# Attention queries masked straight from PSUM on two engines, the row maxima laid out in two halves for 64-row matmuls

**Profiler page.** How to read it: one execution, slowest core, us unless ns; L and a number is a source line. 1 busy time by engine, 2 the same in 40 slices (tenths; PEclk the granted TensorE clock), 3 DMA queues, 4 the chain that set the end, 5 groups by cost and what they waited for, 6 DMA issues and landing times.

```text
span 11511.0 us, 233714 instructions
## 1 busy us (share of the span) xinstructions
PE 9741.0 (85%) x92418; PEld 7723.3 (67%) x92418; DVE 7835.8 (68%) x11721; ACT 6868.7 (60%) x9665; POOL 3141.7 (27%) x1551
## 2 busy tenths in 40 slices
PE   5888888888888888888888888888888888888887
PEld 4666666666666666666666666666666666666666
DVE  5677676676766766767667677676676766766665
ACT  4556665566655666556666556665566655666555
POOL 1223232232222322223223232232232322322223
PEclk8999999999999999999999999999999999999998
DMA  2101111011111111110111101111011111111100
GB/s 43 36 21 23 36 37 36 21 23 36 37 36 28 16 37 37 36 30 13 37 37 37 36 18 27 36 37 36 21 23 36 37 36 25 19 37 37 36 21 22
DMA packets 1695783, 354.73 MB, mean 31 GB/s; under 512 B 1626000, under 2 KB 1629072, under 8 KB 1694608
## 3 DMA queue, kind: packets, MB, share of 16 engines
q1 hardware_dynamic: 1620880, 204.08, 10.9%
q10 hardware_dynamic: 73728, 134.25, 3.1%
HBM read 136.80 MB, written 134.22 MB: 24 GB/s over the span
## 4 chain that ended last, share of the span: by engine, by line
issue 37%; PE 27%; POOL 13%; DVE 11%; ACT 9%; SPq 2%; DMA 1%; ACTq 1%; POOLq 0%; DVEq 0%
POOL pr L1460 7%; PE large L730 6%; PE large L804 4%; PE large L573 2%; PE large L657 2%; PE large L721 2%; PE large L661 2%; ACT ks L948 1%; PE large L677 1%; DVE g L1339 1%; PE small L701 1%; DVE qm L1288 1%; PE large L734 1%; PE large L584 1%; DMA gfo<-x 1%
## 5 line engine op out<-in xcount | busy, mean ns | idle before, releaser
L1460 POOL TENSOR_TENSOR pr<-pr 128x1024 bf16<-128x1024 f32 x1024 | 2017.9, 1971 | 6302.1 <-ACT pr L1013 6283.1
L730 PE MATMUL large<-qm,ks 128*128 128x256 f32 x8192 | 2887.3, 454 | 91.2 <-issue 84.0
L1013 ACT ACTIVATE pr<-large 128x1024 f32<-128x1024 f32 x1024 | 1048.5, 1024 | 1180.3 <-PE large L734 1167.8
L677 PE MATMUL large<-ks,qm 128*128 128x128 bf16 x8192 | 736.8, 258 | 958.4 <-ACT qm L960 601.1
L730 PEld LDWEIGHTS large<-qm,ks 128*128 128x128 f32 x8192 | 1433.4, 219 | 106.1 <-issue 105.9
L1271 DVE TENSOR_REDUCE mx<-large 128x16 f32<-128x1024 f32 x1024 | 1205.7, 1219 | 344.0 <-PE large L677 331.9
L734 PEld LDWEIGHTS large<-mt,pick 128*128 128x128 bf16 x8192 | 870.0, 106 | 738.1 <-issue 183.4
L677 PEld LDWEIGHTS large<-ks,qm 128*128 128x128 bf16 x8192 | 638.7, 116 | 989.9 <-issue 988.2
L1288 DVE TENSOR_SCALAR qm<-qs,head 64x512 f32<-64x512 f32 x1024 | 812.1, 831 | 694.1 <-PE large L734 560.5
L734 PE MATMUL large<-mt,pick 128*128 128x128 bf16 x8192 | 1209.4, 232 | 0.0
L573 PE MATMUL large<-qp,conv_w 128*128 128x512 bf16 x4608 | 1043.3, 380 | 14.7 <-DVE qp L1192 14.7
(11 more groups left out here) (140 smaller groups left out, 18514.5 us busy)
## 6 DMA issues: line engine op xcount, KB each, us to landing
gfo<-x SPq DMA_DIRECT2D x512, 256.0 KB, 3.9
out<-planes ACTq DMA_DIRECT2D x512, 256.0 KB, 2.2
vt<-vs SPq DMA_DIRECT2D x2048, 32.0 KB, 2.9
qm<-pos_t SPq DMA_DIRECT2D x16, 64.0 KB
ks<-c_eye SPq DMA_DIRECT2D x16, 32.0 KB
xt<-L_conv_W SPq DMA_DIRECT2D x2, 144.0 KB
inv_h<-c_inv_h SPq DMA_DIRECT2D x1, 128.0 KB
w_p<-proj_t SPq DMA_DIRECT2D x8, 2.0 KB
```

The lines of the kernel that those rows point to most:

```text
L677: last = nc.tensor.matmul(p[:, (2 * a + hp) * 128:(2 * a + hp + 1) * 128], q_hi, k_hi, start=True, stop=True)
L730: nc.tensor.matmul(o, ks[:, u % 2, 4 * s + a, :], qm[:, u % 2, 4 * s + a, :], start=True, stop=False)
L1013: act(pr[:, s, :, :], slots.get("st", 2 * u + s)[:, :].rearrange("p (a n) -> p a n", a=4), ACT.Exp)\
L1460: eng.tensor_tensor(w.bitcast(bf16)[:, 0::2], w, w.bitcast(bf16)[:, 1::2], ALU.subtract)\
```

**Old kernel.**

- time, median of 3: 11496.23 us (11473.46 to 11506.94)
- profiled execution: time / span: 11512.85 us / 11511.0 us
- PE busy: 9741.0 us (85%)
- DVE busy: 7835.8 us (68%)
- ACT busy: 6868.7 us (60%)
- POOL busy: 3141.7 us (27%)
- mean granted TensorE clock: 0.925
- PE idle ahead of the score matmuls (L677), 512 units: 958.4 us, of it 601.1 us until ScalarE's maskings (L960) ended
- idle of all engines ahead of what reads or writes `qm`: until DVE L1278 / DVE L1288: 227.9 us / 128.4 us
- DVE masking L1288, one: min / median / max: 378 / 474 / 2719 ns
- DVE idle ahead of its maskings: 694.1 us, of it 560.5 us until a `pick` matmul (L734) ended
- chain of waits: issue / PE / POOL / DVE / ACT: 37% / 27% / 13% / 11% / 9%

**Reference program.**

```python
xw = x1.reshape(b, hb, WIN, wb, WIN, half).transpose(0, 1, 3, 2, 4, 5)   # 8x8 windows, 64 tokens
xw = xw.reshape(b * hb * wb, WIN * WIN, half)                            # half = 32
qkv = jnp.einsum('bnc,dc->bnd', xw, w_qkv) + b_qkv
q, k, v = jnp.split(qkv, 3, axis=-1)          # 4 heads of 8 channels
q = q * hc ** (-0.5)
sim = jnp.einsum('bhic,bhjc->bhij', q, k) + pos_emb
attn = jax.nn.softmax(sim, axis=-1)
out = jnp.einsum('bhij,bhjc->bhic', attn, v)
```

**Modification.**

- `qs` is gone. Both engines mask the queries straight from the projection's PSUM slot: `q * (head * scale) + head * b_q`, with the columns `q_scale` and `q_bias` made once.
- VectorE takes the rest of the values first (`value_rest`, now behind ScalarE's value copy instead of its keys), then its two maskings.
- ScalarE's two maskings wait for VectorE's two, and their signal (`act_qm`) frees the PSUM slot that VectorE's values (`dve_v`) freed before.
- The row maxima lie in a 128-column tile, one half in columns 0 to 15, the other in 64 to 79; the transposed tile `mt` is 128 rows high.
- `weights` runs its four f32 matmuls first and then eight `pick` matmuls of 64 rows, in turn from the upper and lower half of the array and into two PSUM banks. Before, it ran two of 128 rows behind each f32 matmul.

```diff
         group = sb("group", [128, 128])
-        pick = sb("pick", [128, 4 * PAIRS * TOK], bf16)
+        pick = sb("pick", [128, 2 * PAIRS * TOK], bf16)
         head = sb("head", [2 * CA, HEADS])
...
         half_pi = sb("half_pi", [128, 1])
+        q_scale = sb("q_scale", [2 * CA, HEADS])
+        q_bias = sb("q_bias", [2 * CA, HEADS])
         conv_step = sb("conv_step", [128, 1])
...
         o2 = y[:, 0, 0:PAIRS * 2 * CA]
-        qs = sb("qs", [2 * CA, PAIRS * TOK])
         vs = sb("vs", [128, 2, 2, 4 * 2 * CA], bf16)
...
         vt = sb("vt", [128, 2, 2, PAIRS, 2, VW], bf16)
-        mx = sb("mx", [128, 2, 4 * PAIRS])
+        mx = sb("mx", [128, 2, 128])
         mt = sb("mt", [128, 2, 128], bf16)
...
                     if nxt and g == 0:
-                        job("qkv", 0, dve_v, 1, 1)
+                        job("qkv", 0, act_qm, 1, 1)
                     if g >= 1:
...
                         scores(0, 1)
-                        job("qkv", 1, dve_v, 2, 1)
+                        job("qkv", 1, act_qm, 2, 1)
                     if nxt and g == 4:
...
                     if u + 2 < UNITS:
-                        job("qkv", u + 2, dve_v, u + 3)
+                        job("qkv", u + 2, act_qm, u + 3)
                     if u + 2 < UNITS:
...
                     eng.wait_ge(dve_mx.sem, dve_mx.now(img, 2 * u + 2))
-                    nc.tensor.transpose(p[0:4 * PAIRS, 0:128], mx[:, u % 2, :], ident[:, :]).then_inc(pe_mt.sem, 1)
+                    nc.tensor.transpose(p[:, 0:128], mx[:, u % 2, :], ident[:, :]).then_inc(pe_mt.sem, 1)
 
...
                     for a in range(4):
-                        o = p[:, a * 256:(a + 1) * 256]
-                        nc.tensor.matmul(o, ks[:, u % 2, 4 * s + a, :], qm[:, u % 2, 4 * s + a, :],
-                                         start=True, stop=False)
+                        nc.tensor.matmul(p[:, a * 256:(a + 1) * 256], ks[:, u % 2, 4 * s + a, :],
+                                         qm[:, u % 2, 4 * s + a, :], start=a % 2 == 0, stop=False,
+                                         skip_group_check=True)
+                    for odd in range(2):
                         for hp in range(2):
-                            m = 2 * (2 * (4 * s + a) + hp)
-                            last = nc.tensor.matmul(o[:, hp * 128:(hp + 1) * 128], pick[:, m * TOK:(m + 2) * TOK],
-                                                    mt[:, u % 2, :], start=False, stop=hp == 1)
+                            m = 8 * s + 4 * odd + 2 * hp
+                            for bank in range(2):
+                                c = 512 * bank + 256 * odd + 128 * hp
+                                rows = slice(64 * bank, 64 * bank + 64)
+                                last = nc.tensor.matmul(p[:, c:c + 128], pick[rows, m * TOK:(m + 2) * TOK],
+                                                        mt[rows, u % 2, :], start=False, stop=(odd, hp) == (1, 1),
+                                                        skip_group_check=True)
                     last.then_inc(pe_st.sem, 1)
...
                             keys(0, img, 1)
-                            queries(0, img)
+                            queries(0, img, nxt)
                         if nxt and g == 3:
-                            queries(1, img)
+                            queries(1, img, nxt)
                         if g == 4 * hf:
...
                     eng.wait_ge(pe_qkv.sem, pe_qkv.now(img, u + 1))
-                    if u >= 1:
-
-                        eng.wait_ge(dve_qm.sem, dve_qm.now(img, u))
                     p = slots.get("qkv", u, nxt)
-                    act(tokens(qs[:, :].rearrange("p (n t) -> p n t", n=PAIRS)), windows(p[0:64, 0:512]),
-                        ACT.Identity, bias=b_q[0:64, :], scale=HC ** -0.5)
                     if u >= 2:
...
 
-                def queries(u, img):
+                def queries(u, img, nxt):
 
...
                         eng.wait_ge(pe_st.sem, pe_st.now(img, 2 * u - 2))
-                    eng.wait_ge(act_qv.sem, act_qv.now(img, u + 1))
-                    q = qs[:, :].rearrange("p (n t) -> p n t", n=PAIRS)
+                    eng.wait_ge(dve_qm.sem, dve_qm.now(img, u + 1))
+                    q = windows(slots.get("qkv", u, nxt)[0:64, 0:512])
                     for h in range(2, HEADS):
-                        last = act(qm[0:64, u % 2, :, h * TOK:(h + 1) * TOK], q, ACT.Copy, scale=head[:, h:h + 1])
+                        last = act(tokens(qm[0:64, u % 2, :, h * TOK:(h + 1) * TOK]), q, ACT.Identity,
+                                   bias=q_bias[:, h:h + 1], scale=q_scale[:, h:h + 1])
                     last.then_inc(act_qm.sem, 1)
...
                     eng.wait_ge(pe_mt.sem, pe_mt.now(img, u + 1))
-                    act(mt[0:4 * PAIRS, u % 2, :], slots.get("mt", u, nxt)[0:4 * PAIRS, 0:128], ACT.Copy,
+                    act(mt[:, u % 2, :], slots.get("mt", u, nxt)[:, 0:128], ACT.Copy,
                         scale=-1.0).then_inc(act_mt.sem, 1)
...
                         if u + 2 < UNITS:
-                            queries(u + 2, i)
+                            queries(u + 2, i, 0)
                         if u + 2 == UNITS:
...
             v.tensor_reduce(st[:, 1:2], taps_in, AX.XY, ALU.add, apply_absolute_value=True).then_inc(setup_dve, 1)
+            eng.wait_ge(setup_dve, 3)
+            v.tensor_scalar(q_scale[:, :], head[:, :], HC ** -0.5, None, ALU.mult).then_inc(setup_dve, 1)
+            v.tensor_scalar(q_bias[:, :], head[:, :], b_q[0:64, :], None, ALU.mult).then_inc(setup_dve, 1)
             eng.wait_ge(setup_pe, 1)
...
                 v.memset(qp[:, :, r:r + 1], 0.0).then_inc(setup_dve, 1)
-            eng.wait_ge(setup_dve, 6)
+            eng.wait_ge(setup_dve, 8)
             v.memset(qp[0:64, 0, :], 0.0).then_inc(setup_dve, 1)
...
 
-            v.tensor_copy(pick[:, :].rearrange("p (n t) -> p n t", t=TOK),
-                          ident[:, 0:4 * PAIRS].unsqueeze(2).broadcast_to((128, 4 * PAIRS, TOK))).then_inc(setup_dve, 1)
-            eng.wait_ge(setup_dve, 9)
+            for b in range(2):
+                rows = slice(64 * b, 64 * b + 64)
+                last = v.tensor_copy(pick[rows, :].rearrange("p (n t) -> p n t", t=TOK),
+                                     ident[rows, 64 * b:64 * b + 16].unsqueeze(2).broadcast_to((64, 16, TOK)))
+            last.then_inc(setup_dve, 1)
+            eng.wait_ge(setup_dve, 11)
 
...
                         eng.wait_ge(pe_sm.sem, pe_sm.now(img, 2 * u + s + 1))
-                        v.tensor_reduce(mx[:, u % 2, s * 16:(s + 1) * 16],
-                                        slots.get("sm", 2 * u + s, nxt)[:, :].rearrange("p (n j) -> p n j", j=TOK),
+                        v.tensor_reduce(mx[:, u % 2, :].rearrange("p (b n) -> p b n", b=2)[:, :, 8 * s:8 * s + 8],
+                                        slots.get("sm", 2 * u + s, nxt)[:, :]
+                                        .rearrange("p (b n j) -> p b n j", b=2, j=TOK),
                                         AX.X, ALU.max).then_inc(dve_mx.sem, 1)
...
 
-                    eng.wait_ge(act_k.sem, act_k.now(img, u + 1))
+                    eng.wait_ge(act_qv.sem, act_qv.now(img, u + 1))
                     v.tensor_tensor(vs[:, u % 2, 1, :], slots.get("qkv", u, nxt)[:, 512:768], vs[:, u % 2, 0, :],
                                     ALU.subtract).then_inc(dve_v.sem, 1)
-
-                def queries(u, img):
-
-                    if u >= 2:
-                        eng.wait_ge(pe_st.sem, pe_st.now(img, 2 * u - 2))
-                    eng.wait_ge(act_qv.sem, act_qv.now(img, u + 1))
-                    q = qs[:, :].rearrange("p (n t) -> p n t", n=PAIRS)
-                    for h in range(2):
-                        last = v.tensor_scalar(qm[0:64, u % 2, :, h * TOK:(h + 1) * TOK], q, head[:, h:h + 1], None,
-                                               ALU.mult)
-                    last.then_inc(dve_qm.sem, 1)
 
...
                      .then_inc(dve_y.sem, 1)
+
+                def queries(u, img, nxt):
+
+                    if u >= 2:
+                        eng.wait_ge(pe_st.sem, pe_st.now(img, 2 * u - 2))
+                    eng.wait_ge(pe_qkv.sem, pe_qkv.now(img, u + 1))
+                    q = slots.get("qkv", u, nxt)[0:64, 0:512].rearrange("p (w n k) -> p n w k", w=WIN, n=PAIRS)
+                    for h in range(2):
+                        o = qm[0:64, u % 2, :, h * TOK:(h + 1) * TOK].rearrange("p n (w k) -> p n w k", w=WIN)
+                        last = v.tensor_scalar(o, q, q_scale[:, h:h + 1], q_bias[:, h:h + 1], ALU.mult, ALU.add)
+                    last.then_inc(dve_qm.sem, 1)
 
...
                         if u + 2 < UNITS:
-                            queries(u + 2, i)
                             value_rest(u + 2, i, 0)
+                            queries(u + 2, i, 0)
                         if layer0:
...
                     mirror(0, n)
```

(8 more changed lines are left out.)

**Effect.** Slower: a run takes 0.77% more time than it did.

The changed kernel takes 11582.95 us (median of 4 runs, 11572.91 to 11588.58) against 11495.92 us: a ratio of 1.0077, 95% interval 1.006 to 1.0095. It is slower by 0.77%, where 11380 us and "faster" were forecast.

A forecast was written before the change was run, and what follows sets the result against it. TensorE, 85% busy, was taken to set most of the end, with VectorE's full queue taking turns in units with convolution and spectrum. 11496 - 150 - 70 - 20 + 120 = 11376 us; predicted 11380, range 11190 to 11540.

The forecast's parts named there:

- faster: Whole kernel: predicted to beat the one before, with chance 0.68, against 0.13 within 0.3% and 0.19 slower.
- half-array matmuls: Weights step, pick matmuls two at a time: 0.2 us less a step, 200 us, perhaps 150 on the path.
- VectorE's maskings from PSUM with the values first: VectorE's query maskings at 660 ns, 170 us less, perhaps 70 on the path; values ahead fill a wait, some 20 us.
- ScalarE's copy dropped: Removing ScalarE's copy of queries into SBUF, 0.68 us a unit, claimed mostly off the path.
- The serial order: Before the scores, ScalarE's maskings wait for VectorE's: 0.8 us charged in about 150 units, 120 us lost.
- ScalarE's maskings from PSUM: In ScalarE's chain before the scores, a masking should cost about what the copy cost, 681 against 714 ns.

**Why the prediction was wrong.**

**The main cause of the slower kernel is the wait that puts ScalarE's two maskings behind VectorE's.** Added alone to the kernel before it cost 1.0% (11609.07 against 11492.31 us); taken out of the changed kernel, by giving ScalarE its copy back, it turned 11583 us into 11340.12; put into that kernel again it gave 11525.21 us. The last two kernels differ in nothing else, and their ratios to the kernel before, 0.9869 and 1.0012, lie 1.45% apart, about 165 us. A series from before to changed can be read off, each step a change of the ratio to the kernel before on the same chip: half-array matmuls -0.04%; VectorE's maskings from PSUM with the values first -1.27%; the wait +1.45%; ScalarE's copy dropped +0.65%; multiplied, +0.77%. In microseconds that is about -8, -144, +165 and +75 us, where the forecast had -150, -90, +120 and nothing: +88 us together instead of -120. The shares hold for this order alone: on a kernel that had all of the change but the half-array matmuls (11541.8 us, ratio 1.0038), these cost 0.4% more instead of nothing.

**TensorE's clock is not needed for the loss.** With the wait alone the mean granted clock was lower (0.918 in the profiled execution, 0.925 in the one before), but TensorE's busy time was 9742.0 against 9741.0 us, and still the kernel lost 1.0%. In the changed kernel one stretch does run at a lower clock, which is told under "Where it shows"; it is 1.56 us an image longer, about 48 us in all, so a part of the loss may come by way of the clock there.

**The serial order was seen, and priced too low.** The forecast had the chain of VectorE's maskings, then ScalarE's, then the scores, and charged 120 us for it, 150 units at 0.8 us; the wait cost about 165. Its count comes to that of the times when TensorE had waited for VectorE before (151). The better count is of units where VectorE's maskings end after ScalarE is ready: in the trace after, ScalarE waits for them 316 times, 516.1 us in all. The trace before could have warned: in 214 of its 512 units VectorE's pair of maskings ended after ScalarE's had begun. What had been the longer of two chains became their sum.

**The half-array matmuls were sized about right on TensorE and wrong on the path: this is the step of the forecast that failed most.** The forecast took 0.2 us a step for them and put 150 of 200 us on the path. The step that forms the weights did fall, by 0.285 us, but with this part alone the kernel took 11484.38 us against 11492.31, within the noise. TensorE's busy time fell by 130.4 us, and most of that came back as waiting: VectorE's maskings grew from 831 to 905 ns on the mean, with more of them beside GpSimd, and TensorE's waits for VectorE grew. Of the terms of the forecast it is the one furthest off, 142 us.

**VectorE's maskings were mis-sized, and the sign of that part was still right.** 660 ns were forecast, 795 measured; the kernel before had a mean of 831 but a median of 474 and a longest of 2719 ns, so most of them got slower. Busy time fell by 36.5 us, not 170. What probably gained is when they end: no masking lasts more than 803 ns in the trace after, and the values no longer come behind them. With the half-array matmuls in both kernels, this part took the time from 11484.38 to 11340.12 us, more than the 90 us that were booked. The gain belongs to the two together, values first and source in PSUM; they were not tried apart. In the trace before, all 250 maskings of more than 660 ns ran beside an instruction of GpSimd; in the trace after, 488 of the 1024 did, and none of them took more than 803 ns. The Trainium skill, SBUF — State Buffer, "Who interferes with whom", says that a `tensor_scalar` of VectorE in a mode with two ports and an instruction of GpSimd hold the pair of ports that they share in turn, each for its whole length. The trace before agrees, with maskings of up to 2719 ns beside GpSimd; the 792 to 803 ns of those from PSUM fit the rule if they do not use the shared pair, which was not tried by itself.

**ScalarE's maskings from PSUM were taken for no dearer than the copy.** They take 769 ns, against 681 for the copy and 714 for a masking from SBUF. Dropping the copy was booked as harmless; beside the wait it made the kernel slower, ratio 1.0077 against 1.0012. In units where VectorE is late, ScalarE's pair lies on the path and is 0.11 us longer (1.44 against 1.33), while the saved 0.68 us lie off it. Over the 316 waits that makes some 35 us, an estimate; what the rest comes from was not taken apart.

**The wait cannot simply be left out of the changed kernel.** Both engines would then read one PSUM bank in the same partitions with nothing to order them. The Trainium skill, PSUM — Partial Sum Buffer, "PSUM bank collisions raise a hardware error", says that two engines at one bank and quadrant at a time is an error, reads against reads too; no run here shows it. Here dropping the copy and needing the wait are one decision, and ScalarE's 0.68 us a unit bought independence.

**Where it shows.** An image is 2.39 us longer. The section from unit 15 to the next image is 3.25 us longer (84.70 to 87.95 us), the 15 units before it together 0.87 us shorter. In that section VectorE's last step of the spectrum (the FFT's elementwise work) meets GpSimd, and TensorE's inverse transform starts 9.60 us into the unit instead of 7.35. It then also runs slower: its first 32 matmuls take 5.39 instead of 3.83 us (means over 31 images). In its first microseconds the granted clock of the changed kernel falls (columns: window, length, busy us and count of PE, PEld, DVE, ACT, POOL, PEclk, DMA share, GB/s):

```profile
5456.00:5460.00 4.00, 1.44 (x37) 1.36 (x37) 3.91 (x8) 1.75 (x3) 2.17 (x2) 0.94 0.00 0
5460.00:5464.00 4.00, 4.00 (x23) 4.00 (x24) 1.42 (x5) 0.00 (x0) 0.00 (x0) 0.64 0.00 0
```

against this stretch of the kernel before:

```profile
5436.00:5440.00 4.00, 4.00 (x57) 3.43 (x56) 3.84 (x10) 1.76 (x4) 2.45 (x2) 1.00 0.01 4
```

TensorE had been busy for 1.44 of 4 us before the clock fell. The changed kernel with ScalarE's copy and without the wait comes to this point earlier: its inverse starts 6.77 us into unit 15, its first 32 matmuls take 3.84 us and the section takes 85.17 us; with the wait put in again these are 9.60, 4.98 and 88.87 us. So the wait can bring the loss in this section. It need not: added alone to the kernel before, it left the section at 84.74 us and the first matmuls of the inverse at 3.84 us, and the kernel was still 1.0% slower, by its other units. How much of the loss is this section's own was not settled. Holding GpSimd's split back until VectorE's step was done gave no gain (11632.49 us), as it only moved the meeting of the two to VectorE's next instructions.

**What to carry to other kernels.**

When two engines share the work on one buffer, ask how late each is on its own before putting one behind the other: the price is not the wait seen so far, but up to the second engine's whole share in every pass where the first is the later. A copy that looks like a waste of an idle engine may be what lets the engines run apart. And where queues of several engines stand full, a faster step on the busiest one is worth what the next engine lets through: here 0.285 us less in each of 1024 steps was worth nothing alone. The kernel with the order around it mended gained 1.3%; how much of that is owed to the shorter step was not tried.

**What the runs showed of the hardware.**

VectorE's `tensor_scalar` of 64 x 512 f32 takes 378 ns at its shortest from SBUF (median 474) and up to 2719 ns beside GpSimd, but 792 to 803 ns from PSUM, in each of 1024, of which 488 ran beside GpSimd. (The one from PSUM adds the bias as well.) The slower source is the steady one.

At the turn of the loop ScalarE starts its next image late in the kernels without the copy. Timeline of the changed kernel, then of the kernel before:

```profile
5181.09 0.63 ACT L932 ACTIVATE y<-g 128x512 f32<-128x512 f32 x1 [5.04 <-issue]
```

```profile
5160.55 0.63 ACT L926 ACTIVATE y<-g 128x512 f32<-128x512 f32 x1 [2.53 <-issue]
```

The gap behind ScalarE's last instruction of an image has a median of 5.3 to 5.5 us in the three kernels that dropped the copy and 2.3 to 2.5 us in the five that have it, and nothing that the profile shows ends it. Unit 0 takes 16.31 us in the changed kernel and 15.06 in the one with copy and wait, 1.25 us an image or 39 us in all. That the longer gap brings this is not shown: the kernel without copy and without half-array matmuls, with a gap of 5.5 us, needs 16.94 us for unit 0, and the kernel before with the wait added, with a gap of 2.4 us, 17.09. The program of ScalarE is 512 instructions shorter without the copy (9153 against 9665); why that lengthens the gap stays open.
